# A two-layer gated cross-attention kernel: identity made on GpSimd, mask maximum in one pass, fewer filler products, 32-column rest values, transfers held behind x

## The chip, the cores and the metric

One Trainium2 chip, eight cores, one launch. Each core computes 256 of the 4 x 512 tokens: core `2b` and core `2b+1` share batch row `b`. There is no traffic between the cores. The time of a run is the device time of the slowest core, in microseconds (us). Engines are called PE (TensorE; PEld is its weight load), DVE (VectorE), ACT (ScalarE), POOL (GpSimd) and SP (SyncE, which only starts transfers here).

## The reference, cut to what matters

```python
x = x + tanh(g_xattn[0]) * L0_xattn(layernorm(x), ctx, ctx, mask, Wq, Wk, Wv, Wu, bu)   # 16 heads of 8, mask 0 -> -1e9
x = x + tanh(g_ffn[0])   * L0_ffn(layernorm(x), Wg, W1, W2)          # 8 experts of 256, top 2, silu
x = x + tanh(g_xattn[1]) * L1_xattn(layernorm(x), ctx, ...)          # keys are cos(K @ Wr + br), softmax over 154
x = x + tanh(g_ffn[1])   * L1_ffn(layernorm(x), kernel, scales, bias)  # rounded to fp8 e4m3, bf16
# shapes: x (4, 512, 128), ctx (4, 154, 128), mask (4, 512, 154) int32, all else f32 or bf16
```

The first attention is the part that the change touches: `softmax(mask(q k^T)) v` for 16 heads over 154 context tokens. A row of the mask that is zero everywhere gives equal weights to all tokens.

## The kernel before, in words

A core's 256 tokens are two tiles, s = 0 and 1, of 128 rows. Each engine runs its own list of steps, written out by hand in `ORDER`; a step `row:0:2` is the function `row` with s = 0, k = 2, and semaphores join the lists. Nothing is reordered at run time, so an engine whose next step waits holds back all that follows.

Start (all lists): SP issues x, mask, ctxw, rest, w1, w2 and kern one behind the other; ACT issues ctx_wk (context, constants and key weights) and first (before the change: identity, query and value weights). PE runs `warm:7:14`, 14 products of zeros 128x512 with a result that nobody reads. Then:

- `kx` (PE L817): key projection in four groups of heads, out of `wk_x`, which ACT spreads from ctx_wk (L459). ACT copies it to f16 `k_hi` (L454), DVE adds the low part (`k_rows`, `k_st`, L629), and four copies of 32 partitions (`k_dve`, L636) put it into the block-diagonal `kdiag`.
- `norm0`, `mask`, `xn0` (DVE): layer norm of x; `kept` = mask != 0 and `any_kept`, its maximum per row; then `xn` = normed x times `any_kept`. POOL gives the inverse deviation `rstd` (L350) and the mask bias `bias_st` (L399).
- `xn0_t` (PE L843, ACT L516): `xn` transposed. `q` (PE L850, ACT L521, DVE L659): queries, as high and low parts.
- `vx` (PE L825, L828; ACT L482, L484): values of 128 tokens and of the 26 rest tokens, the latter in four diagonal blocks by way of `ctx_rest`.
- `row` (PE L890, L893; DVE L665): scores of one group of heads with queries on partitions, of which DVE takes the row maximum. `max` (PE L909, DVE L673): the maxima of two groups transposed and put into the queries. `sc` (PE L927, L932 or L936; ACT L536): the scores again, with keys on partitions, and their exponentials. `av` (PE L959): weighted values. `attn`, `proj` (DVE L684, L685; PE L968): division and output projection.
- `kc`, `z`, `cen` (PE L857, L861, L869): keys of the second attention and its query weights. `max` of the first pair also waits until ACT has read the result of `z`.

Behind these come `up` and `down`, the expert products of both tiles, and a tail in which tile 1's second attention and fp8 layer run with little beside them (`p1_t` is a reciprocal on DVE there, L761).

Of the kernel before, what the change touches and what calls it, by code (L numbers as in the profile page):

```python
# [9 lines left out]
P = 128  # L10
# [10 lines left out]
H, DK = 16, 8  # L21
# [28 lines left out]
FIRST_COLS, FIRST_N = columns([("ident", P), ("wq0", P), ("wv0", P)])  # L50
# [7 lines left out]
def flamingo_half(nc, x, ctx_wk, mask, w_first, w_ctx, w_rest, w1, w2, kern, out):  # L58
# [11 lines left out]
    with ExitStack() as stack:  # L70
# [13 lines left out]

        first_sb = sb("first_sb", [P, FIRST_N], F32)
# [28 lines left out]
        ctx_rest = sb("ctx_rest", [P, HG * (P + ROWS)], F32)  # L114
# [26 lines left out]
        kept = sb("kept", [P, ST, T], BF16)  # L141
# [60 lines left out]
        ident = w_a("ident")  # L202
# [34 lines left out]
        def in_blocks(t, rows):  # L237
# [18 lines left out]
        dve_step, pool_step, bias_ready, rest_bias_ready, score_mm, probs_ready = sems(  # L256
            "dve_step pool_step bias_ready rest_bias_ready score_mm probs_ready")
# [13 lines left out]
        def listed(text):  # L271
# [8 lines left out]
                warm:7:14 kx xn0_t vx xn0_t:1 q q:0:1 q:1 kc row cen row:0:1 z row:0:2 max row:0:3 sc sc:0:1  # L280
                row:1 av max:0:1 row:1:1 row:1:2 sc:0:2 sc:0:3 max:1 av:0:1 row:1:3 sc:0:4 av:0:2 sc:1 max:1:1
                sc:1:1 av:0:3 av:0:4 sc:1:2 av:1 sc:1:3 proj sc:1:4 av:1:1 av:1:2 v1 av:1:3 xn1_t av:1:4 wqk gate
                up proj:1 up:0:1 up:0:2 down up:0:3 xn1_t:1 down:0:1 up:1 gate:1 down:0:2 down:0:3 up:1:1 up:1:2
                x2_t down:1 s1 up:1:3 down:1:1 down:1:2 down:1:3 p1_t o1 x2_t:1 warm:7:2
                s1:1 warm:7:3 xq p1_t:1 warm:7:2 o1:1 warm:7:3 y1 warm:7:4 xq:1 warm:7:5 y1:1
                """),
            "vector": listed("""
                norm0 mask xn0 k_rows k_dve:0:3 k_dve:0:2 k_dve q k_dve:0:1 q:0:1 row row:0:1 row:0:2 max q:1
                row:0:3 row:1 max:0:1 row:1:1 max:1 row:1:2 row:1:3 scales max:1:1 w_fp8 attn proj norm1 xn1
                xn1_t attn:1 gate proj:1 norm1:1 pick xn1:1 down xn1_t:1 down:0:1 gate:1 down:0:2 down:0:3 norm2  # L290
                pick:1 down:1 s1 down:1:1 down:1:2 p1_t down:1:3 norm2:1 o1 norm3 s1:1 xn3 xq p1_t:1 o1:1 norm3:1
# [862 lines left out]
```

## Time and profile before

| | us |
|---|---|
| median of 3 runs | 59.66 (59.4 to 61.17) |
| the profiled execution | 59.33 |
| its spans, eight cores | 57.2, 56.8, 57.5, 57.3, 57.5, 57.4, 56.3, 57.2 |
| busy on core 4: PE, DVE, ACT, POOL | 50.1, 40.8, 28.3, 24.5 |
| HBM read | 3.27 MB |

The profiled execution is 1.83 us longer than the longest span; that share is launch and end. The span runs from the first to the last instruction of a core. Cores are not in step, and the slowest one sets the time; the pages below are of core 4 where no other core is named.

### The profile page before, as it was taken

The numbers are of one execution on the slowest core, as the hardware profiler recorded it, in microseconds if no ns is written. First come the engines' busy times: TensorE is split into PE (matmuls) and PEld (weight loads), VectorE is DVE, ScalarE is ACT, GpSimd is POOL, SyncE is SP. The second block draws the span as 40 slices with busy tenths as digits, with TensorE's granted clock in tenths as the row PEclk, the third lists the DMA queues.
The fourth block names the chain that finished last, engine by engine and source line by source line (L and its number), as shares of the span: only waits on it lengthen the run. The fifth ranks groups of instructions, "written<-read, shape, count | busy, mean of one in ns | idle before, by whom it ended". The sixth has DMA issues, their size and how long they took to land.

```text
span 57.5 us, 1477 instructions; the slowest of 8 cores (56.3 to 57.5 us)
## 1 busy us (share of the span) xinstructions
PE 50.1 (87%) x551; PEld 35.0 (61%) x551; DVE 40.8 (71%) x129; ACT 28.3 (49%) x65; POOL 24.5 (43%) x54
## 2 busy tenths in 40 slices
PE   4999949999899999999999999999999696996400
PEld 1333829954454756767678999999998533533000
DVE  2823399669977488986258786688966899878850
ACT  0831263879499726967943837507295213200000
POOL 6944064079888996061710089203100053233100
PEclk9999999999999999999999999999999999999997
DMA  0698999997000000000000000000000000000011
GB/s 0 125 231 138 214 287 307 330 359 273 6 11 0 0 0 0 11 0 0 0 0 11 11 0 6 0 0 11 0 0 0 0 0 0 0 0 0 0 46 46
DMA packets 1591, 3.49 MB, mean 61 GB/s; under 512 B 176, under 2 KB 1200, under 8 KB 1328
## 3 DMA queue, kind: packets, MB, share of 16 engines
q1 hardware_dynamic: 1296, 3.05, 18.9%
q10 hardware_dynamic: 288, 0.35, 2.4%
q8 instruction: 4, 0.07, 0.5%
q14 instruction: 3, 0.02, 0.2%
HBM read 3.27 MB, written 0.13 MB: 59 GB/s over the span
## 4 chain that ended last, share of the span: by engine, by line
PE 65%; DVE 17%; DMA 9%; issue 3%; POOL 1%; SPq 1%; DVEq 0%
PE ps L1023 13%; DMA mask_sb<-mask 9%; PE ps L959 9%; PE ps L927 5%; PE ps L893 4%; PE ps L1005 3%; PE ps L1006 3%; PE ps L932 3%; PE ps L850 3%; PE ps L1007 3%; PE ps L890 3%; PE ps L968 2%; DVE stats L604 2%; PE ps L828 1%; DVE neg_max L665 1%
## 5 line engine op out<-in xcount | busy, mean ns | idle before, releaser
L350 POOL TENSOR_TENSOR rstd<-var_e,half_neg 128x1 f32<-128x1 f32 (+1 forms) x7 | 4.2, 595 | 17.8 <-DVE var_e L610 17.8
L1071 PE MATMUL ps<-const-float32-0.0 128*128 128x512 bf16 x33 | 10.6, 466 | 0.8 <-PEq L1146 0.8
L1023 PE MATMUL ps<-w_sb,h_sb 128*128 128x128 f32 x64 | 8.4, 279 | 0.0
L1023 PEld LDWEIGHTS ps<-w_sb,h_sb 128*128 128x128 f32 x64 | 7.6, 192 | 0.2 <-issue 0.2
L536 ACT ACTIVATE probs<-ps 128x512 f32<-128x512 f32 x10 | 5.7, 596 | 3.7 <-PE ps L932 2.1
L665 DVE TENSOR_REDUCE neg_max<-ps 128x4 f16<-128x616 f32 x8 | 6.4, 806 | 1.3 <-PE ps L893 1.2
L561 ACT ACTIVATE h_sb<-ps 128x512 f32<-128x512 f32 x8 | 4.8, 599 | 5.2 <-PE ps L1007 5.0
L1071 PEld LDWEIGHTS ps<-const-float32-0.0 128*128 128x128 bf16 x33 | 3.6, 115 | 5.0 <-issue 4.0
L732 DVE SCALAR_TENSOR_TENSOR acc<-ps,wx,acc 128x128 f32<-128x128 f32 x14 | 4.9, 351 | 2.2 <-PE ps L1023 1.9
L1006 PE MATMUL ps<-xn_lo,w_hi 128*128 128x128 f16 x32 | 5.7, 219 | 0.0
L1007 PE MATMUL ps<-xn_hi,w_lo 128*128 128x128 f16 x32 | 5.7, 219 | 0.0
L1005 PE MATMUL ps<-xn_hi,w_hi 128*128 128x128 f16 x32 | 5.7, 219 | 0.0
L378 POOL TENSOR_TENSOR w_lo<-w_s,w_hi 128x512 f16<-128x512 f32 x4 | 4.6, 1160 | 2.4 <-ACT w_s L512 2.4
L893 PE MATMUL ps<-bias_st,identb 128*128 128x308 bf16 x16 | 3.5, 298 | 0.0
L959 PE MATMUL ps<-probs,v_col 128*32 128x128 f32 x64 | 3.3, 280 | 0.0
L927 PE MATMUL ps<-identb,bias_st 128*128 128x512 bf16 x8 | 3.1, 384 | 0.2 <-DVE qst L673 0.2
L959 PE MATMUL ps<-probs,one_col 128*32 128x128 f32 x64 | 3.2, 273 | 0.0
L1006 PEld LDWEIGHTS ps<-xn_lo,w_hi 128*128 128x128 f16 x32 | 3.1, 98 | 0.1
L1005 PEld LDWEIGHTS ps<-xn_hi,w_hi 128*128 128x128 f16 x32 | 3.1, 98 | 0.0
L1007 PEld LDWEIGHTS ps<-xn_hi,w_lo 128*128 128x128 f16 x32 | 3.1, 98 | 0.0
L932 PE MATMUL ps<-qst,kdiag 128*128 128x128 f16 x32 | 3.1, 219 | 0.0
L932 PEld LDWEIGHTS ps<-qst,kdiag 128*128 128x128 f16 x32 | 2.5, 98 | 1.0
(179 smaller groups left out, 109.3 us busy)
## 6 DMA issues: line engine op xcount, KB each, us to landing
w_sb<-w SPq DMA_DIRECT2D x2, 1024.0 KB, 10.8
rest_sb<-w_rest SPq DMA_DIRECT2D x1, 263.5 KB, 6.7
ctxw_sb<-w_ctx SPq DMA_DIRECT2D x1, 193.0 KB, 6.6
first_sb<-w_first ACTq DMA_DIRECT2D x1, 192.0 KB, 5.6
mask_sb<-mask SPq DMA_DIRECT2D x1, 154.0 KB, 5.4
ctx_wk_sb<-ctx_wk ACTq DMA_DIRECT2D x1, 148.5 KB, 3.2
x_sb<-x SPq DMA_DIRECT2D x1, 128.0 KB, 3.1
out<-x SPq DMA_DIRECT2D x2, 64.0 KB, 1.5
```

Source lines behind the costliest of these rows:

```text
L536: nc.scalar.activation(probs[:, s, u, :], bank(SCB + n % 2), ACT.Exp).then_inc(probs_ready, 1)
L665: nc.vector.tensor_reduce(neg_max[:, s, g, :].rearrange("p (j r) -> p j r", r=ROWS)[:, :, MROW], quarters(ROWB + 2 * (g % 2)), X, ALU.max, ...
L732: nc.vector.scalar_tensor_tensor(out=acc[:, s, e % 2, :], in0=ps[:, DOWNB[v % 2], D * (e % 2):D * (e % 2) + D], scalar=wx[:, s, e:e + 1], ...
L893: last = nc.tensor.matmul(o[:, 2 * i:2 * i + 2, :], identb[:, :], bias_st[:, s, :].unsqueeze(1).broadcast_to([P, 2, T]), start=False, stop ...
L927: nc.tensor.matmul(o.rearrange("p (a q) -> p a q", q=P), masks, identb[:, :].unsqueeze(1).broadcast_to([P, HG, P]), start=True, stop=False ...
L932: last = nc.tensor.matmul(o[:, P * j:P * j + P], kdiag[:, u, j, 0:T0], qst[:, s, u, :], start=False, stop=(j == HG - 1), skip_group_check= ...
L959: last = nc.tensor.matmul(o[r, P * part:P * part + P], v, probs[:, s, u, P * j:P * j + P], start=(u == 0 and part == 0), stop=(u == NG and ...
L1005: nc.tensor.matmul(o, w1_hi[:, f, :], xn_hi[:, s, :], start=True, stop=False)
L1006: nc.tensor.matmul(o, w1_hi[:, f, :], xn_lo[:, s, :], start=False, stop=False)
L1007: last = nc.tensor.matmul(o, w1_lo[:, f, :], xn_hi[:, s, :], start=False, stop=True)
L1023: last = nc.tensor.matmul(ps[:, DOWNB[v % 2], D * (e % 2):D * (e % 2) + D], h_sb[:, s, 2 * e + c, :], w2_sb[:, 2 * e + c, :], start=(c == ...
L1071: nc.tensor.matmul(bank(idle), zero.broadcast_to([P, P]), zero.broadcast_to([P, 4 * P]), start=True, stop=True)
```

## The change

- POOL makes the identity (`iota` and a comparison, new step `ident`); the transfer `first` shrinks from 128x384 to 128x256, and all users wait for `ident_set`.
- `kept` is gone: DVE takes one maximum of absolute values over the mask, and the comparisons with zero move into `fill`, `bias_st` and a new small step `rq`.
- 9 fillers ahead of `kx` in place of 14.
- The fourth key block goes to ACT (`k_act`); DVE takes the step `vr` from ACT: the rest values, multiplied with the constant `own_group`.
- `ctx_rest` is gone; the rest values are four products of 32 columns, each with all of `wv0`.
- SP waits for x before it issues ctxw, rest, w1, w2, kern.
- The orders change on all four compute engines.

```diff
-FIRST_COLS, FIRST_N = columns([("ident", P), ("wq0", P), ("wv0", P)])
+FIRST_COLS, FIRST_N = columns([("wq0", P), ("wv0", P)])
...
             "tensor": listed("""
-                warm:7:14 kx xn0_t vx xn0_t:1 q q:0:1 q:1 kc row cen row:0:1 z row:0:2 max row:0:3 sc sc:0:1
+                warm:7:9 kx xn0_t vx xn0_t:1 q q:0:1 q:1 row kc row:0:1 z cen max row:0:2 row:0:3 sc sc:0:1 row:1
...
             sp.dma_start(mask_sb[:, :, :].rearrange("p s t -> p (s t)"), mask[:, :]).then_inc(mask_in, 16)
+            sp.wait_ge(x_in, 16)
             sp.dma_start(ctxw_sb[:, :], w_ctx[:, :]).then_inc(ctxw_in, 16)
...
             nc.gpsimd.memset(half_neg[:], -0.5).then_inc(half_set, 1)
+            nc.gpsimd.iota(diag[:, :], [[1, P]], base=0, channel_multiplier=-1).then_inc(diag_set, 1)
...
-            nc.gpsimd.memset(ctx_rest[:], 0.0).then_inc(pool_zeros, 1)
...
+            def identity(*_):
+                pool.wait_ge(diag_set, 1)
+                nc.gpsimd.tensor_scalar(ident[:, :], diag[:, :], 0.0, 1.0, ALU.is_equal, ALU.mult).then_inc(ident_set, 1)
...
-                settled(nc.vector.tensor_scalar(kept[:, :, :], mask_sb[:, :, :], 0.0, None, ALU.not_equal))
-                nc.vector.tensor_reduce(any_kept[:, :], kept[:, :, :], X, ALU.max).then_inc(kept_ready, 1)
...
+                nc.vector.tensor_reduce(any_kept[:, :], mask_sb[:, :, :], X, ALU.max, apply_absolute_value=True
+                                        ).then_inc(peak_ready, 1)
...
+            def key_block(_, j):
+
+                act.wait_ge(k_st_set, 1)
+                act.wait_ge(kdiag_zero, 1)
+                r = slice(ROWS * j, ROWS * j + ROWS)
+                nc.scalar.activation(kdiag[r, :, j, :], k_st[r, :, :], ACT.Copy).then_inc(k_ready, 1)
...
-                pe.wait_ge(ctx_rest_set, 1)
                 nc.tensor.matmul(ps[:, VB, 0:P], ctx_sb[:, 0:T0], w_a("wv0"), start=True, stop=True)
                 for g in range(NG):
-                    cols = slice(ROWS * g, ROWS * g + ROWS)
-                    last = nc.tensor.matmul(ps[:, VB, P:2 * P][:, cols], ctx_rest[:, P * g:P * g + P],
-                                            w_a("wv0")[:, cols], start=True, stop=True)
+                    last = nc.tensor.matmul(ps[ROWS * g:ROWS * g + ROWS, VB, P:2 * P], ctx_wk_sb[:, T0:T0 + ROWS],
+                                            w_a("wv0"), start=True, stop=True, skip_group_check=True)
```

What the orders make of it stands in the compiled rows. PE before, from the end of the queries to the first `sc`. L857 is `kc`, L890 and L893 one `row`, L869 `cen`, L861 `z`, L909 `max`.

```order
L857 MATMUL ps<-ctx_wk_sb,ctxw_sb 128x154 [waits ctxw_in]
L890 MATMUL ps<-kdiag,qst 128x2x154 [waits k_ready,idents_set,bias_ready,q_ready_0]
...
L869 MATMUL ps<-centre,rest_sb 128x128 [waits q_ready_0,centre_set,rest_in]
L890 MATMUL ps<-kdiag,qst 128x2x154 [waits q_ready_0]
...
L861 MATMUL ps<-kz,ctxw_sb 128x154 [waits kc_ready]
L890 MATMUL ps<-kdiag,qst 128x2x154 [waits max_done_0]
...
L909 MATMUL ps<-ident,neg_max 128x128 [waits z_read,max_done_0]
...
L890 MATMUL ps<-kdiag,qst 128x2x154 [waits max_done_0]
...
L927 MATMUL ps<-identb,bias_st 128x512 [waits v_ready,q_shifted_0]
```

The same stretch of PE now. L900 is `row`, L867 `kc`, L871 `z`, L879 `cen`, L919 `max`, L937 `sc`.

```order
L900 MATMUL ps<-kdiag,qst 128x2x154 [waits k_ready,idents_set,bias_ready,q_ready_0]
...
L867 MATMUL ps<-ctx_wk_sb,ctxw_sb 128x154 [waits ctxw_in]
L900 MATMUL ps<-kdiag,qst 128x2x154 [waits q_ready_0]
...
L871 MATMUL ps<-kz,ctxw_sb 128x154 [waits kc_ready]
L879 MATMUL ps<-centre,rest_sb 128x128 [waits q_ready_0,centre_set,rest_in]
L919 MATMUL ps<-ident,neg_max 128x128 [waits z_read,max_done_0]
...
L900 MATMUL ps<-kdiag,qst 128x2x154 [waits max_done_0]
...
L900 MATMUL ps<-kdiag,qst 128x2x154 [waits max_done_0]
...
L937 MATMUL ps<-identb,bias_st 128x512 [waits v_ready,q_shifted_0]
```

`kc` is behind the first `row`; `max` is ahead of the third `row`, with two rows between it and `sc`, where one stood.

ACT at the start, before (L459 spreads key and query weights, L454 is `k_hi`, L516 the transposed `xn`, L521 `q_hi`):

```order
L459 ACTIVATE wk_x<-ctx_wk_sb 128x16x24
L459 ACTIVATE wq_x<-first_sb 128x16x24
L454 ACTIVATE k_hi<-ps,ctx_wk_sb 128x616
L516 ACTIVATE xn_t<-ps 128x128 x2
L521 ACTIVATE q_hi<-ps 128x256
```

and now (L463, L451, L517, L522 are the same four; L480 and L481 are the f16 and bf16 identities, L459 is `k_act`):

```order
L463 ACTIVATE wk_x<-ctx_wk_sb 128x16x24
L463 ACTIVATE wq_x<-first_sb 128x16x24
L480 ACTIVATE identb<-ident 128x128
L481 ACTIVATE ident<-ident 128x128
L451 ACTIVATE k_hi<-ps,ctx_wk_sb 128x616
L517 ACTIVATE xn_t<-ps 128x128 x2
L486 ACTIVATE v_col<-ps 128x4x4x8
L522 ACTIVATE q_hi<-ps 128x256
L459 ACTIVATE kdiag<-k_st 32x4x154
L522 ACTIVATE q_hi<-ps 128x256
```

The two identities and `v_col` stand ahead of `q_hi` now, and the key block between its two parts.

PE between tile 0's last `av` and its `proj`, now (L969 `av` of the rest tokens, L937 and L942 one `sc`, L919 `max`, L978 `proj`); before, two `sc` and an `av` of tile 1 stood in that gap:

```order
L969 MATMUL ps<-probs,onerest_col 32x128 x4
L937 MATMUL ps<-identb,bias_st 128x512 [waits probs_ready,q_shifted_1]
L942 MATMUL ps<-qst,kdiag 128x128 x4
L937 MATMUL ps<-identb,bias_st 128x512 [waits probs_ready,q_shifted_1]
L942 MATMUL ps<-qst,kdiag 128x128 x4
L919 MATMUL ps<-ident,neg_max 128x128 [waits q_shifted_1,max_done_1]
L978 MATMUL ps<-rest_sb,att_t 128x128 [waits att_t_ready_0,rest_in]
```

## Rows read from the trace of the kernel before

**Rows 1.** Cores: span and granted clock of each.

```profile
core 2: 57.5 us, clock 1.000
core 4: 57.5 us, clock 0.994
```

**Rows 2.** Chain that ended last, core 4: start us, us, what.

```profile
1.16 5.41 DMA mask_sb<-mask
...
8.25 0.30 PE ps L843
...
11.56 0.26 PE ps L857 x2
11.83 0.27 PE ps L890 x2
12.10 0.37 PE ps L893 x2
...
15.25 0.39 PE ps L927
...
24.17 0.32 PE ps L927
24.49 0.22 PE ps L932 x4
...
44.63 0.36 DVE acc L732
```

**Rows 3.** Chain of waits of core 2, first 12 us.

```profile
0.76 6.00 PE ps L1071 x14
6.77 1.06 PE ps L817 x8
...
7.91 0.79 ACT k_hi L454
...
8.72 0.87 DVE k_st L629
...
10.61 0.39 DVE qst L659
11.00 0.03 issue
11.03 0.32 DVE kdiag L636
11.35 0.28 issue
11.63 0.31 PE ps L890 x2
```

**Rows 4.** Timeline of core 2: start us, us, engine, instruction, [idle before <-releaser].

```profile
3.71 0.52 ACT L459 ACTIVATE wk_x<-ctx_wk_sb 128x384 f32<-128x384 f32 x1 [0.57 <-DMA ctx_wk_sb<-ctx_wk]
4.72 0.52 ACT L459 ACTIVATE wq_x<-first_sb 128x384 f32<-128x384 f32 x1 [0.48 <-DMA first_sb<-w_first]
...
15.09 0.39 PE L927 MATMUL ps<-identb,bias_st 128*128 128x512 bf16 x1 [0.17 <-DVE qst L673]
...
55.08 0.35 DVE L797 SCALAR_TENSOR_TENSOR x<-y_b,gates,x 128x128 f32<-128x128 bf16 x1
```

**Rows 5.** Timeline of core 4, same columns.

```profile
4.96 0.71 POOL L350 TENSOR_TENSOR rstd<-var_e,half_neg 128x2 f32<-128x2 f32 x1 [0.66 <-DVE var_e L610]
...
6.78 0.52 ACT L459 ACTIVATE wq_x<-first_sb 128x384 f32<-128x384 f32 x1 [2.26 <-DMA first_sb<-w_first]
...
12.50 2.50 DVE L665 TENSOR_REDUCE neg_max<-ps 128x4 f16<-128x616 f32 x3 [0.34 <-PE ps L893]
...
24.41 0.95 DVE L684 RECIPROCAL inv_sum<-ps 128x128 f32<-128x128 f32 x1
...
25.39 0.29 DVE L685 TENSOR_TENSOR att_t<-ps,inv_sum 128x128 f32<-128x128 f32 x1
...
44.07 0.15 DVE L761 RECIPROCAL r<-sum 128x1 f32<-128x1 f32 x1
```

**Rows 6.** Page, part 6: transfers, KB, us from issue to landing; and the slices' rate.

```profile
GB/s 0 125 231 138 214 287 307 330 359 273 6 11 0 0 0 0 11 0 0 0 0 11 11 0 6 0 0 11 0 0 0 0 0 0 0 0 0 0 46 46
...
first_sb<-w_first ACTq DMA_DIRECT2D x1, 192.0 KB, 5.6
```

More of the change, by code:

```diff
@@ L82, in tile_sems @@
             return [[sem(f"{name}_{s}") for s in range(ST)] for name in text.split()]
+        diag = sb("diag", [P, P], I32)
+        ident = sb("ident", [P, P], F32)
         first_sb = sb("first_sb", [P, FIRST_N], F32)
@@ L279, in flamingo_half @@
             "tensor": listed("""
-                warm:7:14 kx xn0_t vx xn0_t:1 q q:0:1 q:1 kc row cen row:0:1 z row:0:2 max row:0:3 sc sc:0:1
[L281 to L285, printed above, removed]
+                warm:7:9 kx xn0_t vx xn0_t:1 q q:0:1 q:1 row kc row:0:1 z cen max row:0:2 row:0:3 sc sc:0:1 row:1
+                av max:0:1 row:1:1 row:1:2 sc:0:2 av:0:1 row:1:3 max:1 sc:0:3 sc:0:4 av:0:2 av:0:3 av:0:4 sc:1
+                sc:1:1 max:1:1 proj av:1 sc:1:2 sc:1:3 av:1:1 sc:1:4 xn1_t av:1:2 av:1:3 av:1:4 up up:0:1 wqk
+                proj:1 gate v1 up:0:2 down up:0:3 xn1_t:1 down:0:1 gate:1 up:1 down:0:2 down:0:3 up:1:1 up:1:2
+                x2_t down:1 s1 up:1:3 down:1:1 down:1:2 down:1:3 p1_t o1 x2_t:1 warm:7:2 s1:1 warm:7:3 xq p1_t:1
+                warm:7:2 o1:1 y1 warm:7:3 warm:7:4 xq:1 warm:7:5 y1:1
                 """),
             "vector": listed("""
[L288 to L291, printed above, removed]
+                norm0 mask rq xn0 xn0:1 k_rows k_dve k_dve:0:1 q k_dve:0:2 vr q:0:1 row row:0:1 q:1 max row:0:2
+                scales row:0:3 row:1 max:0:1 row:1:1 max:1 row:1:2 row:1:3 attn max:1:1 proj norm1 xn1 xn1_t
+                w_fp8 attn:1 proj:1 norm1:1 gate xn1:1 pick xn1_t:1 down down:0:1 down:0:2 gate:1 down:0:3 pick:1
+                norm2 down:1 s1 down:1:1 down:1:2 down:1:3 p1_t norm2:1 o1 norm3 s1:1 xn3 xq p1_t:1 o1:1 norm3:1
                 ys xn3:1 yb xq:1 x4 ys:1 yb:1 x4:1
@@ L440, in gate_weights @@
                 nc.gpsimd.tensor_tensor(wg_lo[:, :], wg_s[:, :], wg_hi[:, :], ALU.subtract).then_inc(gate_w_set, 1)
-            run("gpsimd", {"bias": mask_bias, "bias_r": rest_bias, "early": context_blocks, "sums": sum_blocks, "centre": centring, "v1": value_bias, "w_lo": low_up_weights, "x_bu": residual,
+            run("gpsimd", {"bias": mask_bias, "bias_r": rest_bias, "ident": identity, "sums": sum_blocks, "centre": centring, "v1": value_bias, "w_lo": low_up_weights, "x_bu": residual,
                  "norm0": lambda *_: inverse_deviation(0, 0), "zred": cosine_arguments,
@@ L583, in _ @@
             nc.scalar.activation(scratch[:, :], half_neg[:, 0:1], ACT.Exp)
-            run("scalar", {"wk": key_weights, "wq": query_weights0, "kx": keys, "idents": identities, "xn0_t": copy_xn0, "q": queries, "vhi": values, "v1": second_values,
+            run("scalar", {"wk": key_weights, "k_act": key_block, "wq": query_weights0, "kx": keys, "idents": identities, "xn0_t": copy_xn0, "q": queries, "vhi": values, "v1": second_values,
                  "cen": centred_weights,
@@ L641, in mask_kept, with query_scale, query_norm @@
                 dve.wait_ge(mask_in, 16)
-                settled(nc.vector.tensor_scalar(kept[:, :, :], mask_sb[:, :, :], 0.0, None, ALU.not_equal))
-                nc.vector.tensor_reduce(any_kept[:, :], kept[:, :, :], X, ALU.max).then_inc(kept_ready, 1)
-            def query_norm(*_):
+                nc.vector.tensor_reduce(any_kept[:, :], mask_sb[:, :, :], X, ALU.max, apply_absolute_value=True
+                                        ).then_inc(peak_ready, 1)
+            def query_scale(*_):
                 dve.wait_ge(rstd_ready[0], 1)
-                dve.wait_ge(kept_ready, 1)
-                settled(nc.vector.tensor_tensor(rstd_q[:, :], rstd[:, 0, :], any_kept[:, :], ALU.mult))
-                for s in range(ST):
-                    scale(0, s, x_sb[:, s, :], xn[:, 0, s, :], rstd_q[:, s:s + 1])
+                dve.wait_ge(peak_ready, 1)
+                settled(nc.vector.scalar_tensor_tensor(out=rstd_q[:, :], in0=any_kept[:, :], scalar=0.0,
+                                                       in1=rstd[:, 0, :], op0=ALU.is_gt, op1=ALU.mult))
+            def query_norm(s, _):
+                scale(0, s, x_sb[:, s, :], xn[:, 0, s, :], rstd_q[:, s:s + 1])
             def norm0(*_):
@@ L1044, in turn_p1 @@
                 for c in range(2):
-                    last = nc.tensor.transpose(ps[0:TH, P1B[s], P * c:P * c + P], p1[:, s, TH * c:TH * c + TH], ident)
+                    last = nc.tensor.transpose(ps[0:TH, P1B[s], P * c:P * c + P], p1[:, s, TH * c:TH * c + TH], ident[:, :])
                 last.then_inc(p1_tr[s], 1)
@@ L1106 @@
         "wu0": a["L0_xattn_Wu"].reshape(NG, HG, DK, P).transpose(1, 0, 2, 3).reshape(P, P),
-        "bu0": rows(a["L0_xattn_bu"]), "ident": _np.eye(P, dtype=_np.float32),
+        "bu0": rows(a["L0_xattn_bu"]),
         "g": rows(_np.stack([a["g_xattn"], a["g_ffn"]], 1)),
```

80 lines of the change are left out of this document (38 added, 42 removed).

## Prediction

> **What bounds the kernel now.** I read the list of cores first, because the slowest sets the time: cores 2 and 4 tie at 57.5 us [rows 1]. Then the chain of waits of both. They begin differently. On core 4 the mask is what is late: it lands 5.4 us after its issue, at 6.57, and `xn` and its transposition follow at 8.25 [rows 2]. On core 2 the mask is early and the fillers are late: 14 of them take 6.00 us, to 6.76, though `wk_x`, all that `kx` needs, was ready at 3.71 + 0.52 = 4.23 [rows 3, 4]. From the end of `kx` at 6.77 + 1.06 = 7.83 its chain goes on through `k_hi`, `k_st`, the four key blocks and one half of the queries to the first `row` at 11.63 [rows 3]. Core 4 has its first `row` at 11.83 by the other way, through PE [rows 2]. So two different waits end within 0.2 us of each other, and both must go if the slowest core is to gain.
>
> From there on the cores are alike. The first `sc` stands at 15.25 on core 4 and 15.09 on core 2 [rows 2, 4]. The last DVE instruction of core 2 starts at 55.08, 39.99 later [rows 4]. On core 4 the chain from 15.25 on is PE without a gap until the last expert is added at 44.63 [rows 2], and DVE ends it. I therefore cost the change by one number, the start of the first `sc` on the slowest core, and add what the new orders lose behind it.
>
> **Part 1, fillers and `kx`.** Nine fillers at 6.00/14 = 0.43 us end at 0.76 + 3.86 = 4.62 [rows 3], and `wk_x` is there. But core 2's fillers ran 0.43 each to the very end, which is 512 columns at 1.2 GHz, and its `kx` at 2.4 GHz took 1.06. The five fillers that go were run at the slow level, and `kx` now stands in their place: where the clock rises as late as on core 2, `kx` costs 2 x 1.06 = 2.12 and ends at 6.74. The gain is 7.83 - 6.74 = 1.09, not 5 x 0.43 = 2.15.
>
> **Part 2, the key chain on the slow-clock core.** The chain of rows 3 has one key block less on DVE (0.32, to ACT). So: `k_hi` 6.82 to 7.61, `k_st` 7.63 to 8.50, two blocks to 9.20, queries 0.39 to 9.59, third block 9.62 to 9.94, 0.28 until PE starts: first `row` at 10.22 against 11.63. What must be hidden for that:
> - ACT's key block. No row shows 32x616 on ACT; it lies between 0.3 and the 0.79 of `k_hi`, which has the same 616 elements per partition [rows 3]; I take 0.79. Behind `q_hi` at about 8.9 it ends near 9.7, under the 9.94 of DVE's last block. Without that cover it would cost what it passes 9.94 by.
> - `wq_x` and the two identities now stand ahead of `k_hi` on ACT. They need `first`. It landed at 4.7 on core 2 and 6.75 on core 4 [rows 4, 5]. Now 128 KB and not 192, and with the large transfers held until x, only x, mask, ctx_wk and first (558 KB) are in flight. The slices of the page (1.44 us each, 125 + 231 + 138 GB/s) had moved about 710 KB by 5.75 [rows 6], so 558 KB should be there at about 5.0. Then `wq_x` ends at 5.5, the identities at about 6.1, below 6.82.
> - the mask path: mask by about 5.0, its maximum one DVE pass; `rstd` ends at 4.96 + 0.71 = 5.67 [rows 5] and becomes the last of the three, so `xn` is there at about 6.2, not 8.1. It is under the `kx` path. Core 4's 1.7 us wait for the mask is gone, and `kx` bounds every core.
> - POOL: iota is an unknown. Three memsets and a copy for the rest values go, iota and the identity come. Bounds 0.3 and 1.2 us; `wk_x` is zeroed before ctx_wk lands either way, so 0.
> - ctxw, rest and w1 start 2.3 us later but do not share with the first four. `kc` wants ctxw at about 10.8. I cost 0, with a rival below. Values by 32-column products: shorter on PE, which waits for ACT there: 0.
>
> **Part 3, from the first `row` to the first `sc`.** Before, 15.09 - 11.63 = 3.46 [rows 3, 4]. Now, with R the first `row`: `row` 0.61 and `kc` 0.26 [rows 2], second `row` at R + 0.87. DVE starts its first maximum at R + 0.71 and each takes 0.83 (three in 2.50) [rows 5], so the second ends at R + 2.37. `z` and `cen` fit in before. `max` waits for that second maximum, PE idle for some 0.4 us. Then two transpositions (0.2) and two more `row` (1.22) stand ahead of `sc`: R + 3.85. In the old order one of these two filled the wait. Loss 0.39. First `sc` on the slowest core: 10.22 + 3.85 = 14.07, against 15.25: gain 1.18.
>
> **Part 4, behind it.** PE has the same work in another order, and most of the moves meet no wait. Two do. `proj` needs `attn`: reciprocal and product end at 25.39 + 0.29 = 25.68, 1.51 after the `av` of the rest at 24.17 [rows 2, 5]. Before, 1.7 us of PE work lay between; now two `sc` (0.54 each) and a `max` (0.2), 1.3. Loss 0.3 with the semaphore. And the reciprocal of `p1_t`, 0.15 at 44.07 in DVE's wait for the last experts [rows 5], now stands behind the last addition, on the chain: 0.2. Fewer passes in the mask (one DVE instruction) are already in part 2. `y1` ahead of three fillers: DVE's order is unchanged there, 0.
>
> **Sum.** 57.5 - 1.18 + 0.3 + 0.2 = 56.8 for the span, and 59.33 - 0.68 = 58.65 for the execution. The median of before is 0.33 above its profiled execution. I do not add that: part of the spread must come from how late the clock rises, and a rise later than 6.74 costs less now. Forecast 58.7.
>
> **A rule against the change.** Core 2's fillers at 0.43 throughout and its `kx` at 1.06 show that the level rose only after 6 us of unbroken PE work [rows 3]. The Trainium skill (TensorE: Matmul & The Clock Gate, "What's actually happening") says that the slow level is the default and that activity of the PE lifts it. By that rule five fillers fewer can cost more than part 1 has: the lift itself may come later. This is rival D.
>
> **The rivals.**
> - A, the forecast: 58.3 to 59.3. 0.53.
> - B, the orders lose nothing: ACT's block is nearer 0.3, `proj` and `max` find their inputs, or no core rises late. Without the losses of parts 3 and 4: 58.65 - 0.39 - 0.5 = 57.8. For it: cores where the clock rises earlier have their `kx` done up to 1 us sooner. Against: the maximum is over eight cores. 0.27.
> - C, a transfer takes the place of the fillers. If `first` lands at F, `k_hi` cannot start before F + 1.1, so `row` comes later once F passes 5.7; at the old 6.75 of core 4, `row` is at 11.3, `sc` at 15.1, and the time 59.33 - 0.1 + 0.5 = 59.7: no change. Or ctxw lands after 10.8 and holds the second `row`; it gives 59.0 to 59.9. For it: 5.6 us for 192 KB on core 4 [rows 6]. Against: what it queued with is held back. 0.12.
> - D, slower: the clock does not rise at about 6.8 on some core because PE's work thins out (after `kx` it waits for `xn` and ACT). Then transpositions, values and queries run at half speed. PE has some 1.7 + 3.6 us from 6.74 to the end of the queries, 12.0 in place of 9.9, so `row` at 12.0, 1.8 later: 60.5, and above 61 if the rows are slow too. It decides from where the rise is later than about 8.7, since half of what passes 6.8, less the slack on PE, eats the 0.68. Against: PE is busy without a gap until 6.74 on just the cores where the rise is late. 0.08.
>
> **Numbers.** This kernel's measurement can tell about 2% from no change, 58.47 to 60.85 around 59.66. Faster: B and a part of A, 0.37. Slower: most of D, 0.06. Within: 0.57. The range for 8 in 10 runs from B's end, 57.8, to C's, 59.8. The forecast's own range is 58.3 to 59.3.
>
> **What would show it.** On the slowest core of the new profile: the last filler at about 4.6; `kx` 2.1 us where the clock is late; `xn` before the end of `kx`; `first` landed by 5.5; the first `row` at 10.2 and the first `sc` 3.85 behind it with PE idle before `max`; DVE's last instruction about 40.5 after that `sc`. The prediction is wrong if the distance from `sc` to the end grows by more than 1 us, if `wq_x` starts after 5.8, or if products after 8.7 still run at 1.2 GHz.

## The result and the profile after

| | before | after |
|---|---|---|
| median, same chip, in turn | 59.3 us (6 runs) | 58.59 us (6 runs, 58.52 to 58.82) |
| ratio, 95% interval | | 0.9888 [0.9845, 0.9932] |
| the profiled execution | 59.33 | 58.52 |
| its longest span | 57.5 | 56.7 |

The forecast was 58.7 us, no change that 2% can tell. It is 1.1% faster, and the interval lies clear of 1. Some executions of a kernel are some per cent longer, with single cores or a die granted a lower clock: medians and ranges here hold them, ratios and intervals leave them out, and where all or nearly all executions of a kernel are such, no ratio stands.

The list of cores after the change (span, mean granted TensorE clock), against [rows 1]:

```profile
core 2: 56.7 us, clock 1.000
...
core 5: 56.6 us, clock 0.998
```

The chain that ended last on core 2 (start us, us, what), against [rows 3] up to the first `row` and [rows 2] behind it. L1081 are the fillers, L829 `kx`, L645 the key blocks, L900 the first product of a `row`, L531 the result of `z`, L919 `max`, L937 and L942 one `sc`:

```profile
0.77 4.00 PE ps L1081 x9
4.76 2.00 PE ps L829 x8
...
6.85 0.78 ACT k_hi L451
...
7.66 0.87 DVE k_st L630
...
9.24 0.48 DVE qst L670
...
9.75 0.32 DVE kdiag L645
10.07 0.25 issue
10.32 0.31 PE ps L900 x2
...
12.36 0.40 ACT z_k L531
...
14.38 0.22 PE ps L937
...
22.99 0.30 DVE att_t L696
...
23.43 0.46 PE ps L978 x2
...
24.46 0.32 PE ps L937
...
44.16 0.35 DVE acc L743
44.51 0.08 DVE r L772
```

On this core the key chain is the one forecast, step for step: `kx` at the slow level, `k_hi`, `k_st`, the blocks, and the first `row` at 10.32, where 10.22 was forecast. Behind it stand the two losses of the new order, `max` behind the result of `z` and `proj` behind DVE's division.

That the fillers and `kx` ran at 1.2 GHz is read from their durations: nine fillers in 4.00 are 0.44 each, while an `sc` product of the same 512 columns takes 0.22 at 14.38. The granted clock reads 1.00 for this stretch on core 2, before and after the change, so the first microseconds can't be read from it.

The timeline of the same core (start us, us, engine, instruction, [idle before <-releaser]), against [rows 4]:

```profile
0.87 0.24 POOL L329 IOTA diag<- 128x128 int32 x1
...
4.68 0.53 ACT L463 ACTIVATE wq_x<-first_sb 128x384 f32<-128x384 f32 x1 [0.22 <-DMA first_sb<-w_first]
4.69 0.47 DVE L651 TENSOR_REDUCE any_kept<-mask_sb 128x2 f32<-128x308 int32 x1
...
9.07 0.71 ACT L459 ACTIVATE kdiag<-k_st 32x616 f16<-32x616 f16 x1
...
11.03 1.67 DVE L676 TENSOR_REDUCE neg_max<-ps 128x4 f16<-128x616 f32 x2 [0.26 <-PE ps L903]
...
12.90 0.27 PE L919 MATMUL ps<-ident,neg_max 128*128 128x128 f16 x2 [0.35 <-ACT z_k L531]
...
14.22 0.38 PE L937 MATMUL ps<-identb,bias_st 128*128 128x512 bf16 x1
...
23.43 0.46 PE L978 MATMUL ps<-rest_sb,att_t 128*128 128x128 f32 x2 [0.40 <-DVE att_t L696]
```

`first` and the mask are there by 4.7, ACT's key block takes 0.71 and ends at 9.78, under DVE's last block (10.07). The first `sc` stands at 14.22, against 15.09 here and 15.25 on core 4 before.

Core 5, with 56.6 us nearly as long, is bound by something else. Its timeline, and then the start of its own chain:

```profile
5.71 0.47 DVE L651 TENSOR_REDUCE any_kept<-mask_sb 128x2 f32<-128x308 int32 x1 [1.16 <-DMA mask_sb<-mask]
...
6.99 0.30 PE L853 MATMUL ps<-ident,xn 128*128 128x128 f32 x1 [0.92 <-DVE xn L615]
```

```profile
1.15 4.72 DMA first_sb<-w_first
...
5.90 0.22 ACT wq_x L463
...
6.82 0.67 ACT k_hi L451
...
10.17 0.31 PE ps L900 x2
```

The mask is late there too, and PE idles 0.92 for `xn`, but what the first `row` at 10.17 waits for is `first`: it lands at 5.87, and `wq_x` and the two identities stand ahead of `k_hi` on ACT, which starts 0.75 after `kx` has ended (4.56 + 1.51 = 6.07). On core 4 before, the mask led the chain. So there are again two waits that end together, `kx` on core 2 and `first` on core 5, 1.3 and 1.6 us earlier than the two of before (11.63 and 11.79).

On all eight cores the distance from the first `row` to the first `sc` is 3.90 (3.46 before), and from there to DVE's last instruction 40.20 (39.99 before). So the three parts of the sum can be read on their own: the slowest core's first `row` moved from 11.79 (15.25 - 3.46) to 10.32, 1.47 gained; 0.44 is lost up to `sc`, and 0.21 behind it. That leaves 0.82, and the longest span fell by 0.8.

### The profile page after: what moved, and what is told of

It is laid out like the page before. It is cut to its first block, busy times and chain, and to the rows that moved or that the text cites. A ratio compares the mean times of both kernels' runs of the same rounds, so it can differ in the third digit from the quotient of the medians.

```text
span 56.7 us, 1466 instructions; the slowest of 8 cores (55.7 to 56.7 us)
## 1 busy us (share of the span) xinstructions
PE 49.2 (87%) x546; PEld 34.8 (61%) x546; DVE 39.7 (70%) x128; ACT 28.5 (50%) x65; POOL 24.7 (44%) x54
## 4 chain that ended last, share of the span: by engine, by line
PE 69%; DVE 19%; issue 3%; ACT 2%; POOL 1%; DVEq 0%; ACTq 0%
PE ps L1033 13%; PE ps L969 9%; PE ps L1081 8%; PE ps L903 5%; PE ps L829 4%; PE ps L900 3%; PE ps L1015 3%; PE ps L937 3%; PE ps L1016 3%; PE ps L1017 3%; PE ps L942 2%; DVE inv_sum L695 2%; DVE kdiag L645 2%; DVE stats L605 2%; DVE k_st L630 2%
## 5 line engine op out<-in xcount | busy, mean ns | idle before, releaser
L1081 PE MATMUL ps<-const-float32-0.0 128*128 128x512 bf16 x28 | 8.9, 459 | 0.8 <-PEq L1156 0.8
L1081 PEld LDWEIGHTS ps<-const-float32-0.0 128*128 128x128 bf16 x28 | 3.0, 111 | 3.8 <-issue 2.7
L969 PE MATMUL ps<-probs,v_col 128*32 128x128 f32 x64 | 3.3, 280 | 0.0
L969 PE MATMUL ps<-probs,one_col 128*32 128x128 f32 x64 | 3.2, 273 | 0.0
L942 PE MATMUL ps<-qst,kdiag 128*128 128x128 f16 x32 | 3.1, 219 | 0.0
L942 PEld LDWEIGHTS ps<-qst,kdiag 128*128 128x128 f16 x32 | 2.5, 98 | 1.0
L937 PE MATMUL ps<-identb,bias_st 128*128 128x512 bf16 x8 | 3.1, 381 | 0.0
```

The lines of the kernel that those rows point to most:

```text
L937: nc.tensor.matmul(o.rearrange("p (a q) -> p a q", q=P), masks, identb[:, :].unsqueeze(1).broadcast_to([P, HG, P]), start=True, stop=False ...
L942: last = nc.tensor.matmul(o[:, P * j:P * j + P], kdiag[:, u, j, 0:T0], qst[:, s, u, :], start=False, stop=(j == HG - 1), skip_group_check= ...
L969: last = nc.tensor.matmul(o[r, P * part:P * part + P], v, probs[:, s, u, P * j:P * j + P], start=(u == 0 and part == 0), stop=(u == NG and ...
L1081: nc.tensor.matmul(bank(idle), zero.broadcast_to([P, P]), zero.broadcast_to([P, 4 * P]), start=True, stop=True)
```

## The experiments

The kernel before is "old", the changed one "new". Each run was taken in turn with the kernel before on the same chip, and ratios are to that one.

### The fillers alone, the wait for x alone, both

```diff
-                warm:7:14 kx xn0_t vx xn0_t:1 q q:0:1 q:1 kc row cen row:0:1 z row:0:2 max row:0:3 sc sc:0:1
+                warm:7:9 kx xn0_t vx xn0_t:1 q q:0:1 q:1 kc row cen row:0:1 z row:0:2 max row:0:3 sc sc:0:1
```

> The kernel before with nine fillers in place of 14, nothing else. Theory (two waits end together: fillers with kx, and the mask): kx ends up to 1.1 us sooner, but on cores where the mask lands at 6.2 to 6.6 us the first sc stays at 14.9 to 15.25, so the slowest span stays at 57.2 to 57.5 and the time within 0.3 us of before. Rival (the fillers alone were the bound): 58.3, 1.0 us less.

Measured: 62.25 us (61.08 to 62.6, 4 runs) beside 60.31 (59.62 to 62.66, 7 runs). Both theories fell: nine fillers in the old kernel are a loss of about 2 us. It is not the chip's own spread: in these four executions 15 of 32 cores were granted less than 0.97 of the clock, in the seven of the kernel before beside them 6 of 56. PE on core 2, the slowest with 60.8 us, by the timeline (L817 `kx`, L843 the turned `xn`, L850 the queries, L890 the first `row`), and the granted clock in 40 slices from the page:

```profile
4.95 1.31 PE L817 MATMUL ps<-ctx_wk_sb,wk_x 128*128 128x154 f32 x8 [0.18 <-ACT wk_x L459]
8.48 0.45 PE L843 MATMUL ps<-first_sb,xn 128*128 128x128 f32 x1 [2.22 <-DVE xn L614]
...
10.96 3.62 PE L850 MATMUL ps<-xn_t,wq_x 128*128 128x128 f32 x16
...
15.03 0.30 PE L890 MATMUL ps<-kdiag,qst 64*128 64x308 f16 x2
```

```profile
PEclk9999965555999999999999999999999999999995
```

`kx` runs mostly at the high level (1.31 where it takes 1.21 at best), PE then idles 2.22 us for the mask's `xn`, and what follows is granted half the clock (0.50 on core 2 from 8.5 to 14.0): the queries take 3.62 in place of 1.95, and the first `row` is at 15.03, later than with 14 fillers (11.63). A part of that is the mask itself, first read at 6.83 here and at 4.50 on that core before. On cores 1 and 3, whose mask is early (idle 0.49 and 0.47), the first `row` is at 9.69 and 9.87. This is rival D, in the kernel that I had not forecast it for.

```diff
+            sp.wait_ge(x_in, 16)
             sp.dma_start(ctxw_sb[:, :], w_ctx[:, :]).then_inc(ctxw_in, 16)
```

> The kernel before with SP's wait for x ahead of its five later transfers, nothing else. Theory of two waits: the mask lands by 5.0 us everywhere, the mask-bound cores lose 0.5 us, but cores whose 14 fillers end at 6.76 stay at 57.4 to 57.5: time within 0.3 us of before. Rival (the transfers alone give the gain): 58.4 to 58.6.

Measured: 59.18 us (58.88 to 60.14, 4 runs), 0.9857 [0.9741, 0.9972]. First rows at 10.24 to 11.34, the longest span 57.1. The time lies nearer the rival than the theory, though the interval reaches to 0.2 us of no change. The mask pass starts at 4.75 to 6.00 now, and the mask-bound cores have their first `row` by 11.19. The slowest is bound by `kx`, as the theory has it, but its 14 fillers ended 0.3 sooner than on core 2 before (5.71 against 6.00), which no wait for x explains: a part of this gain may be the draw of how early the clock rose.

> The kernel before with nine fillers and SP's wait together. Theory of two waits: the slowest kx ends at 6.75 in place of 7.83, the old order loses nothing before the first sc, so the slowest first sc is at 14.0 and the time 1.0 to 1.2 us under before, more than the two edits alone added up (0 to 0.4), and 0.1 us or more under the changed kernel. Rival (the rest of the change, key block on ScalarE, one mask pass, new orders, carries the gain): no more than 0.4 us.

Measured, with both edits: 62.41 us (60.55 to 64.5, 4 runs), with 10 of 32 cores below 0.97. Theory and rival expected a gain, and neither foresaw a loss. In the profiled execution (60.55) seven cores have their first `row` at 9.69 to 11.52. Core 2, with the mask at 6.20 and PE idle 1.28 before `xn`, has its queries at 3.48 and the first `row` at 12.99, and sets the time. The wait for x makes the mask earlier, not early on every core.

### The gap closed by fillers

What was open: is it the idle time between `kx` and `xn` that costs the clock, or the smaller number of fillers ahead? Then nine ahead and five behind must bring the time back, since PE does the same work.

```diff
-                warm:7:14 kx xn0_t vx xn0_t:1 q q:0:1 q:1 kc row cen row:0:1 z row:0:2 max row:0:3 sc sc:0:1
+                warm:7:9 kx warm:7:5 xn0_t vx xn0_t:1 q q:0:1 q:1 kc row cen row:0:1 z row:0:2 max row:0:3 sc sc:0:1
```

> The kernel before with nine fillers ahead of kx and the other five behind it, ahead of the turn of xn. Theory of the clock: the old kernel with nine fillers was slow (61 to 62.6) because PE stood idle 2 us and more between kx and xn, not because kx took the place of fillers; with the five in that gap no core's queries take over 2.1 us, the mask-bound cores are as before and the time is 59.0 to 59.8. Rival (the clock falls because kx stands in place of fillers): queries of 3.3 us again, above 61.

Measured: 59.48 us (59.19 to 61.25, 10 runs) beside 59.54, 0.9975 [0.9934, 1.0016]. PE on core 7, whose mask is late, by the timeline (L1071 are fillers):

```profile
4.73 1.59 PE L817 MATMUL ps<-ctx_wk_sb,wk_x 128*128 128x154 f32 x8
6.16 1.25 PE L1071 MATMUL ps<-const-float32-0.0 128*128 128x512 bf16 x5
8.42 0.30 PE L843 MATMUL ps<-first_sb,xn 128*128 128x128 f32 x1 [1.02 <-DVE xn L614]
...
9.79 1.95 PE L850 MATMUL ps<-xn_t,wq_x 128*128 128x128 f32 x16
```

`xn` is as late as in old_fill9, but the gap is 1.02 and the queries are at full speed, here and on all eight cores. Over all ten executions 2 of 80 cores are below 0.97, beside 8 of 184 of the kernel before. The gap costs the clock, some 2.0 us: each against its own runs of before, old_fill9 is 1.94 above and this one 0.06 below. And with the clock kept nothing is gained either: the first `row` of core 7 is at 11.94, by its late mask.

Over the fourteen profiled executions (before, after, these and those below) PE's idle time before the first `xn` can be read on each of 112 cores. On the 99 where it is 1.13 or less the queries never took over 2.02. On the 13 with 1.25 to 2.59 they took 2.65 to 3.62 on six: five of the six cores of old_fill9 and old_fill9_hold, one of seven in new kernels. No threshold follows from that; a risk does. Nor is the idle time all of it: between 1.28 and 1.77 the clock fell on three of three cores of the old kernel and on none of five of new ones, few as they are. What makes the new kernels hold it there stays open.

### 14 fillers, and no wait for x, in the new kernel

```diff
-                warm:7:9 kx xn0_t vx xn0_t:1 q q:0:1 q:1 row kc row:0:1 z cen max row:0:2 row:0:3 sc sc:0:1 row:1
+                warm:7:14 kx xn0_t vx xn0_t:1 q q:0:1 q:1 row kc row:0:1 z cen max row:0:2 row:0:3 sc sc:0:1 row:1
```

> The changed kernel with 14 fillers again. Theory: kx ends at 7.83 on a core where the clock rises late, in place of 6.75, and the first row, first sc and the end follow by 1.1 us: time 59.6. Rival (transfers and order carry the gain): 58.6 to 58.8, as the changed kernel.

Measured: 59.56 us (59.02 to 59.65, 4 runs), 0.9892 [0.9777, 1.0006]. PE on core 2, by the timeline:

```profile
6.64 1.21 PE L829 MATMUL ps<-ctx_wk_sb,wk_x 128*128 128x154 f32 x8
...
11.41 0.31 PE L900 MATMUL ps<-kdiag,qst 64*128 64x308 f16 x2 [0.35 <-DVE kdiag L645]
```

`kx` starts 2.1 later than in the changed kernel, at the high level, and the first `row` is 1.09 later; 59.6 was expected of the time. That it is part 1's 1.09 to the digit is luck, since the clock rises at another time in every execution. In this kernel taking the five fillers away gains about 1 us on the slowest core of a trace and 0.8 by the medians of the same chip (58.74 below); the two ratios to the kernel before, this one and 0.9849, have intervals that overlap and would not show it alone. In the old kernel the same edit costs 2.

```diff
-            sp.wait_ge(x_in, 16)
             sp.dma_start(ctxw_sb[:, :], w_ctx[:, :]).then_inc(ctxw_in, 16)
```

> The changed kernel without SP's wait for x. Theory of the clock (what two runs with nine fillers in the old kernel showed: where PE stood idle some 2 us after kx, the queries ran at half speed, 3.3 to 3.6 us for 1.95): mask and first land at 6.2 to 6.7 on some cores, xn is turned at 7.5 or later, 1.5 us and more after kx, and on some core the queries take over 3 us: 60 to 62 us. Rival (a late mask costs only its own lateness): first row at 11.2, first sc at 15.1, queries 2.0 us on all cores, 59.4 to 59.7.

Measured: 59.13 us (58.8 to 60.56, 5 runs) beside 59.91, 0.988 [0.9806, 0.9954]; the changed kernel itself, measured with it (below), 58.74, 0.9849 [0.9789, 0.9909]. The medians can't be told apart, and neither the theory's 60 to 62 nor the rival's 59.4 to 59.7 came. The profiled execution, the longest with 60.56, shows what a late mask can do. Its slowest core, 6, by the timeline:

```profile
6.82 0.47 DVE L650 TENSOR_REDUCE any_kept<-mask_sb 128x2 f32<-128x308 int32 x1 [2.09 <-DMA mask_sb<-mask]
6.99 0.52 ACT L462 ACTIVATE wq_x<-first_sb 128x384 f32<-128x384 f32 x1 [2.60 <-DMA first_sb<-w_first]
...
8.11 0.45 PE L852 MATMUL ps<-ident,xn 128*128 128x128 f32 x1 [2.35 <-DVE xn L614]
...
9.77 2.65 PE L859 MATMUL ps<-xn_t,wq_x 128*128 128x128 f32 x16
```

Mask and `first` land late as before the change, PE idles 2.35, and the queries run in part at the low level (granted 0.50 from 8 to 11): first `row` at 12.37, span 58.8. The other seven cores are at 57.2 or under. On core 5 of the same execution PE idles 1.50 and the clock holds. In the ten profiled executions with the wait, of either kernel, the mask pass started at 6.32 at the latest; that the wait prevents such a core is likely, not shown.

### The changed kernel again

> The changed kernel once more, on the chip of the three that follow. Every theory expects 58.5 to 58.8 where the kernel before gives 59.3, with row to sc 3.90 us apart on every core and no core whose queries take more than 2.0 us.

Measured: 58.74 us (58.49 to 59.34, 6 runs), ratio above. The two distances are 3.90 and 40.2 again. The slowest core is 7 this time, and its chain begins with `first`, which lands at 6.08: `k_hi` starts at 7.03 by the chain, 1.3 after `kx` has ended at 5.74, and the first `row` is at 10.38. Its mask is late too (maximum at 5.92), and PE idles 1.46 for `xn`, with the clock held.

### The fourth key block back on DVE, and a larger `first`

```diff
-                norm0 mask rq xn0 xn0:1 k_rows k_dve k_dve:0:1 q k_dve:0:2 vr q:0:1 row row:0:1 q:1 max row:0:2
+                norm0 mask rq xn0 xn0:1 k_rows k_dve k_dve:0:1 q k_dve:0:2 k_dve:0:3 vr q:0:1 row row:0:1 q:1 max row:0:2
...
-                wk wq idents kx xn0_t xn0_t:1 vhi q k_act:0:3 q:0:1 q:1 kc gates z cen sc sc:0:1 w_up w_up:0:1
+                wk wq idents kx xn0_t xn0_t:1 vhi q q:0:1 q:1 kc gates z cen sc sc:0:1 w_up w_up:0:1
```

> The changed kernel with the fourth key block back on VectorE, none on ScalarE. Theory: on a core bound by kx the last block ends 0.32 later, so kx to row grows by 0.3 (3.5 to 3.8) and with it the time: 58.9 to 59.1 against 58.6 to 58.7. Rival (ScalarE's 0.71 us block delays the second half of the queries by as much, so nothing is won): no change.

Measured: 58.99 us (58.69 to 59.35, 10 runs) beside 59.54, 0.9916 [0.9877, 0.9955]. Core 0, by the timeline:

```profile
4.56 1.97 PE L829 MATMUL ps<-ctx_wk_sb,wk_x 128*128 128x154 f32 x8
...
10.43 0.31 PE L900 MATMUL ps<-kdiag,qst 64*128 64x308 f16 x2 [0.70 <-DVE kdiag L645]
```

The first `row` is 3.90 after the end of `kx`; core 2 of the changed kernel has 10.32 - 6.75 = 3.57. So the block is worth 0.33, as costed (0.32). On five other cores `first` leads the chain, and there `row` is 4.64 to 4.65 behind its landing, where it is 4.30 with ACT's block. The median, against the 58.59 to 58.74 of the changed kernel, agrees, though the intervals of the ratios overlap.

```diff
-FIRST_COLS, FIRST_N = columns([("wq0", P), ("wv0", P)])
+FIRST_COLS, FIRST_N = columns([("wq0", P), ("wv0", P), ("unused", P)])
...
```

> The changed kernel with w_first as large as before (192 KB, its last 128 columns used by nobody); the identity still comes from GpSimd. Theory: the mask and first land 0.2 to 0.4 us later, which is under kx on most cores: time within 0.3 us. Rival (the smaller transfer carries a part of the gain, since a late mask delays xn and lets the clock fall): 59.2 and more, with a core whose queries take over 2.1 us.

Measured: 58.67 us (58.64 to 59.34, 5 runs), 0.9847 [0.9775, 0.9918]; the added 64 KB are read by nobody. No difference in the median, so the rival's 59.2 did not come. The profiled execution, 59.34, shows what a late `first` costs. Its slowest core, 5, has this chain:

```profile
1.15 5.68 DMA first_sb<-w_first
...
7.77 0.67 ACT k_hi L451
...
11.13 0.31 PE ps L900 x2
```

`first` lands at 6.83, `row` is at 11.13, and on core 3 at 6.52 and 10.81; the clock held on both, with queries of 2.02 and 1.99. On eleven cores of new kernels with nine fillers and ACT's block where `first` leads the chain and lands between 5.45 and 6.83, the first `row` stands 4.29 or 4.30 behind the landing. Whether the larger transfer or chance made it land that late, one profiled execution does not tell.

### The order behind `row`

```diff
-                warm:7:9 kx xn0_t vx xn0_t:1 q q:0:1 q:1 row kc row:0:1 z cen max row:0:2 row:0:3 sc sc:0:1 row:1
+                warm:7:9 kx xn0_t vx xn0_t:1 q q:0:1 q:1 row kc row:0:1 z cen row:0:2 max row:0:3 sc sc:0:1 row:1
```

> The changed kernel with PE's first max behind the third row, as in the old order. Theory: row to sc goes from 3.90 to 3.46 to 3.55 us on every core and the time falls by 0.3 to 0.45. Rival (DVE, not PE, sets the pace behind the first sc, since its maxima end at the same time either way): row to sc shrinks but sc to end grows by as much, time unchanged.

Measured: 58.44 us (57.93 to 59.71, 6 runs) beside 59.91, 0.9765 [0.9706, 0.9825]. The timeline of core 2:

```profile
12.14 0.30 PE L900 MATMUL ps<-kdiag,qst 64*128 64x308 f16 x2
...
12.66 0.27 PE L919 MATMUL ps<-ident,neg_max 128*128 128x128 f16 x2
...
13.37 0.38 PE L937 MATMUL ps<-identb,bias_st 128*128 128x512 bf16 x1
```

`row` fills PE's wait and `max` has none. From the first `row` (9.99) to `sc` it is 3.38, on all cores 3.38 to 3.40 in place of 3.90, and 40.20 behind it as before: 0.5 gained and none given back, more than the 0.35 to 0.44 expected of `row` to `sc`. By the medians it is 0.3 (58.74 with it). That it was not only the second maximum shows on core 2 of the changed kernel: there DVE's second maximum was done at 11.03 + 1.67 = 12.70 and the result of `z` at 12.76, and the trace names the latter.

The next kernel has that edit, and undoes three more moves of the change:

```diff
-                wk wq idents kx xn0_t xn0_t:1 vhi q k_act:0:3 q:0:1 q:1 kc gates z cen sc sc:0:1 w_up w_up:0:1
+                wk wq idents kx xn0_t xn0_t:1 vhi q k_act:0:3 q:0:1 q:1 kc z gates cen sc sc:0:1 w_up w_up:0:1
...
-                sc:1:1 max:1:1 proj av:1 sc:1:2 sc:1:3 av:1:1 sc:1:4 xn1_t av:1:2 av:1:3 av:1:4 up up:0:1 wqk
+                sc:1:1 max:1:1 av:1 proj sc:1:2 sc:1:3 av:1:1 sc:1:4 xn1_t av:1:2 av:1:3 av:1:4 up up:0:1 wqk
...
-                norm2 down:1 s1 down:1:1 down:1:2 down:1:3 p1_t norm2:1 o1 norm3 s1:1 xn3 xq p1_t:1 o1:1 norm3:1
+                norm2 down:1 s1 down:1:1 down:1:2 p1_t down:1:3 norm2:1 o1 norm3 s1:1 xn3 xq p1_t:1 o1:1 norm3:1
```

> The changed kernel with four moves in the orders: first max behind the third row; ScalarE reads z ahead of the gates; proj behind tile 1's first av; the reciprocal of p1_t ahead of the last two additions. Theory: 0.4 from the first two, 0.3 from proj (PE waited 0.40 us for att_t, 0.25 more than its order needs), 0.1 from the reciprocal: 57.8 to 58.0. Rival (these waits are absorbed by later ones): no better than with the first move alone.

Measured: 59.12 us (58.69 to 59.38, and one execution of 77.45, with 0.67 to 0.77 of the clock granted), 0.9884 [0.9817, 0.9951]. The further gain did not come, and more than the first move's 0.5 was lost again: from `sc` to the end it is 40.86, 0.66 more. The timeline of core 4:

```profile
12.99 0.62 POOL L367 TENSOR_SCALAR g_bu<-rest_sb,gates 128x128 f32<-128x128 f32 x1 [5.43 <-ACT gates L498]
...
14.62 0.82 POOL L396 TENSOR_SCALAR bias_st<-mask_sb,fill 128x154 bf16<-128x154 int32 x1
15.55 0.31 PE L900 MATMUL ps<-kdiag,qst 64*128 64x308 f16 x2 [0.75 <-issue]
```

With `gates` behind `z` on ACT, POOL's product with the gates starts at 12.99, in new_max_late at 11.90. Tile 1's mask bias stands behind it in POOL's list and is ready at 15.44, and the next `row` starts 0.11 later, after 0.75 us of idle time (the trace names no releaser; in the kernel `row` waits for that tile's `bias_ready`). It stands 1.79 behind the first `sc`, in new_max_late 0.97, so 0.82 is lost. The swap at `proj` gives 0.35 of it back at first, though `av:1`, put into `proj`'s wait of 0.40, waits itself 0.31 for the exponentials of tile 1: two `sc` further on PE is 0.47 behind. But `proj` comes later by it, and tile 0's next layer norm with it, and the transposition of its result (L992) stands 0.65 behind again, on this core's chain. A move that looked free on ACT was paid on PE, two engines on.

```diff
-                warm:7:9 kx xn0_t vx xn0_t:1 q q:0:1 q:1 row kc row:0:1 z cen max row:0:2 row:0:3 sc sc:0:1 row:1
+                warm:7:9 kx xn0_t vx xn0_t:1 q q:0:1 q:1 row kc row:0:1 z cen row:0:2 max row:0:3 sc sc:0:1 row:1
...
-                norm2 down:1 s1 down:1:1 down:1:2 down:1:3 p1_t norm2:1 o1 norm3 s1:1 xn3 xq p1_t:1 o1:1 norm3:1
+                norm2 down:1 s1 down:1:1 down:1:2 p1_t down:1:3 norm2:1 o1 norm3 s1:1 xn3 xq p1_t:1 o1:1 norm3:1
```

> The changed kernel with the first max behind the third row and the reciprocal of p1_t ahead of the last two additions. Theory: row to sc 3.38 as in the run with the first move alone, sc to end 40.1 in place of 40.2: 58.0 to 58.3 in undisturbed runs, faster than both kernels.

Measured: 58.08 us (57.71 to 58.35, 6 runs) beside 59.54, 0.975 [0.9689, 0.981]. It is the best kernel of the study: its longest run is under the shortest of the changed kernel, 58.49. The distances are 3.38 to 3.40 and 40.19 to 40.22: the gain is that of `max`, and the reciprocal moved off the chain gives nothing that shows, where 0.1 was expected; it stood there with 0.08.

## Why the prediction was right, and where not

**What bounds it: right on the slowest core, wrong as a claim on all.** The sum followed the fillers and `kx`, and the slowest core ended that way. But "`kx` bounds every core" missed. It took mask and `first` to be there by about 5.0 on all of them. The mask is first read at 4.69 on core 2 and at 5.71 on core 5, and `wq_x` starts at 4.68 and at 5.90. The latter is past the 5.8 that the prediction itself gave as a sign of being wrong, on a core 0.1 us short of the slowest. Over the seven profiled executions of new kernels with nine fillers and the wait, the chain up to the first `row` goes through `kx` on 21 of 56 cores, through `first` on 15, through x and POOL's `rstd` on 18, and through the mask on 2. In new_again, new_first_192 and new_four_moves the slowest core is one of those of `first`. The error cost little here because `first` on core 5 ended 0.15 before `kx` on core 2; which of them is last is a draw.

**Part 1: right.** Fillers to 4.77 (4.62 forecast), `kx` at the slow level to 6.76 (6.74). Only core 2 had it slow throughout (2.19 by the timeline); the other seven took 1.31 to 1.77. That the slowest core is one with a late rise is what the 1.09 rests on, and new_fill14 gives about as much back.

**Part 2: right, 0.1 short.** First `row` at 10.32 (10.22). The missing tenth is one half of the queries, 0.48 where [rows 3] had 0.39. ACT's block took 0.71 (0.79 taken) and stayed hidden; new_key_vector prices it on DVE at 0.33 (0.32). iota took 0.24, below the lower bound of 0.3, and cost nothing.

**Part 3: the size nearly right, the cause only half.** 3.90 for 3.85, loss 0.44 for 0.39. The prediction said `max` waits for the second maximum. On core 2 that and the result of `z` come within 0.06 us of each other, the latter last, and new_max_late shows that one `row` between covers either.

**Part 4: each loss is there, the sum of 0.5 was too large, and 0.2 was measured.** `proj` waits 0.40 (0.3 forecast): `att_t` ends at 23.29 and PE starts at 23.43. The reciprocal of `p1_t` has 0.08 of the chain (0.2), and new_max_p1 finds nothing to win there. From `sc` to the last expert's addition it is 44.16 - 14.22 = 29.94, against 45.02 - 15.25 = 29.77 before. [rows 2] has the first of the two additions; the second is this line of core 4's chain:

```profile
45.02 0.36 DVE acc L732
```

So that stretch is 0.17 longer, with 0.40 of waiting in it, and PE's own time fell by 0.2. The likely reason can be read, but was not run by itself: an `sc` product behind the 32-column products of `av` takes 0.32 until the next starts, as at 24.46 and in [rows 2] at 24.17, and behind another `sc` or `row` 0.22, as at 14.38. The new order has 6 turns from `av` to another step up to 30 us, the old one 8, and two turns at 0.1 would be the 0.2.

**The sum: near by errors that partly cancel.** The first `row` came 0.10 later than forecast, part 3 lost 0.05 more, and part 4 0.29 less, together 0.14 below the forecast span of 56.8; 56.7 was measured. The mechanism of the slowest core was right, the last tenth of the agreement is luck.

**Rival D, rightly kept, wrongly reasoned.** The clock held in the changed kernel. The reason given against D, PE busy to 6.74 on just the cores where the level rises late, is not what protects it. On four of the six cores that fell in these runs it had risen early, with `kx` at 1.27 to 1.31 and done near 6, and a late `xn` then left PE idle. An early mask keeps that idle time short: in the two profiled executions of the changed kernel only one core of 16 idled longer than 1.13 before `xn`, and its clock held too. That is not the whole of it, since new kernels held the clock at idle times at which the old one with nine fillers lost it, and what else they have stays open. The executions without a trace point the same way, though they don't show what took the clock: the lowest clock of any core in the twelve of the changed kernel is 0.978, while in the 41 of the kernel before that were measured beside the experiments 20 of 328 cores are below 0.97. The prediction costed fillers and mask as two terms that add up; they depend on each other. The Trainium skill (TensorE: Matmul & The Clock Gate, "What's actually happening") has the slow level as the default and activity as what lifts it, and the runs agree: with the idle time filled by products that nobody reads (old_fill9_5), the queries are back at 1.95, at a granted clock of 1.00.

**Rival C: its mechanism occurred, its price did not.** It said that `row` comes later once `first` lands past 5.7. On core 5 `first` landed at 5.87 and led the chain, but `row` stood 4.30 behind it and not 4.55, at 10.17, under the 10.32 of core 2. In new_again it set the time, at 6.08 and 10.38, and in new_first_192 at 6.83 and 11.13, with 59.34 for the execution, inside C's 59.0 to 59.9. The two identities ahead of `k_hi` on ACT are 0.29 and 0.20 of the 4.30; an order with them behind `k_hi` was not run. The other half of C did not occur: `kc` found ctxw at 10.83.

## What to carry to other kernels

Warm-up products can do two jobs: PE is at work on them while its clock rises, and they make the first real product so late that no long gap opens behind it. Before taking some away, read how long the engine will then wait for the next input on each core, the late ones above all. Read a change of order by the distance between two marks that is the same on all cores (here 3.46, 3.90 and 3.38 from `row` to `sc`), which shows half a microsecond in a single trace. Follow the chain of every core that is within some tenths of the slowest back to its first transfer: a late neighbour on the page (here the mask) need not be what is waited for. And before a step is moved into another's wait, look up when its own input comes, and who stands behind it on the engine that it feeds.

## What was not expected of the hardware

- After an idle time of 1.3 to 2.6 us on PE, behind the first products at 2.4 GHz, the queries ran at 1.2 GHz (granted 0.50, 3.3 to 3.6 us for sixteen products that take 1.95) on five of six cores of the old kernel with nine fillers, and a part of them on one of seven in new ones. In the old kernel with nine fillers it cost about 2 us.
- The fall can come well after the idle time has ended: on core 4 of old_fill9 PE is back at work at 8.80 behind 2.59 us of idle time, the granted clock is still 1.00 up to 10.0, and 0.50 from 11 to 13.
- Where the mask lands is spread over the cores of one execution by about a microsecond even with the large transfers held back: its first reader starts at 4.69 on core 2 and at 5.71 on core 5 after the change. `first` is spread as much, with its reader at 4.68 and 5.90 on the same cores.
- A full-width 16-bit product took 0.32 us to the next one's start when 32-column products of 32-bit values stood ahead of it, and 0.22 otherwise.
